# Ten of sixteen chunks of a transformer block's preparation moved into its attention loop

### What is the reference?

```python
xn = _layernorm(x, axis=-1)
x = x + attention(xn) + ffn(xn)
# attention: softmax over a causal window of 32, heads of 8, then Wo
# ffn, with x the normalised rows, 8192 x 128:
logits = x @ w_router.T                       # 16 experts
_, top_idx = jax.lax.top_k(logits, 1)
scores = jax.nn.sigmoid(logits) * one_hot(top_idx)
expert_out = expert[top_idx](scores * x)      # silu(gate) * up, then down
shared = jax.nn.silu(x @ w_gate.T) * (x @ w_up.T) @ w_down.T
out = shared + expert_out
```

### What was edited?

Six chunks are prepared ahead of attention in place of 16. Chunk 6 + n is prepared in batch n (n from 0 to 9): its statistics and scaling on VectorE one batch earlier, its turn after item 4 and its logits after item 9 of batch n, both through the shared banks. The routing moves from batches 0 to 3 to batches 10 to 13. The scatters, with the loads of the experts' weights, start in pair 7 and go two per pair; their rows come from the input by a DMA, since the resident rows have by then been added to. The first stage's instructions and loads are also put in another order: q's and k's weights are waited for apart from the others, and the first six inputs of the last chunks go behind the first stacks.

```diff
+FIRST_CHUNKS = 6
+PREP_AT, LOGIT_AT = 4, 9
+EARLY_X = 10
-ROUTE_AT = [(0, 1), (0, 3), ... (3, 12), (3, 15)]
-RANK_AT = (0, 15)
+ROUTE_AT = [(10, 1), (10, 3), ... (13, 12), (13, 15)]
+RANK_AT = (10, 15)
+SCATTERS_FROM = 7
...
+    if FIRST_CHUNKS + n < PAIRS and j in (PREP_AT, LOGIT_AT):
+        uses.append(("prep" if j == PREP_AT else "logit", FIRST_CHUNKS + n, 0))
...
@@ sync
-            for i in (0, 1):
-                sp.wait_ge(xnT_stored[i], 16)
-                load_xnT(i, plain)
-            sp.wait_ge(stacks_masked, 2)
-            stack_parts(0, plain)
-            stack_parts(1, plain)
+            for n in range(2):
+                sp.wait_ge(stacks_masked, n + 1)
+                stack_parts(n, plain)
+            for i in (0, 1):
+                load_xnT(i, plain)
+            for c in range(EARLY_X, PAIRS):
+                load_x(c)
+            stack_max(0, plain)
             sp.wait_ge(stacks_masked, SLOTS)
             stack_parts(2, plain)
-            stack_max(0, plain)
...
@@ gpsimd
+            def load_send(g):
+                if g >= 2:
+                    pool.wait_ge(sent[g % 2], 16 * PT * (g // 2))
+                pool.dma_start(send[:, g % 2, :, 0:D], x_by_chunk[g]).then_inc(send_loaded[g % 2], 16)
             def scatter(g):
...
+                if g + 1 < PAIRS:
+                    load_send(g + 1)
+                pool.wait_ge(send_loaded[b], 16 * (g // 2 + 1))
                 for k in range(PT):
                     t = g * PT + k
-                    nc.gpsimd.tensor_scalar(send[:, b, k, 0:D], x_res[:, t, :] if g >= 2 else send[:, b, k, 0:D],
+                    nc.gpsimd.tensor_scalar(send[:, b, k, 0:D], send[:, b, k, 0:D],
                                             send_scale[:, t:t + 1], send_shift[:, t:t + 1], ALU.mult, ALU.add)
...
             for i in range(PAIRS):
-                if i >= 2:
-                    scatter(i)
                 if i >= 1:
                     add_bo(i - 1)
-                if i == 1:
-                    scatter(0)
-                    scatter(1)
-                while next_expert < min(EXPERTS, 2 * (i - 1)):
+                for c in (FIRST_CHUNKS + 2 * i + 1, FIRST_CHUNKS + 2 * i + 2):
+                    if c < PAIRS:
+                        make_rstd(c)
+                while next_scatter < min(PAIRS, 2 * (i - SCATTERS_FROM + 1)):
+                    scatter(next_scatter)
+                    next_scatter += 1
...
+                while next_expert < min(EXPERTS, 2 * (i - SCATTERS_FROM + 1)):
                     load_expert(next_expert)
@@ scalar
+            def take_prep(c):
+                b = shared_wait_out(act, [("prep", c, 0), ("logit", c - 2, 0)], plain)
...
+                act.activation(chunkT[c % 2], shared_bank[b][:, :], ACT.Copy).then_inc(shared_used[b], 1)
+            def store_prep(c):
+                shared_wait_used(act, [("prep", c, 0)], plain)
+                act.dma_start(xnT_dram[c], chunkT[c % 2]).then_inc(xnT_stored[c % 2], 16)
@@ tensor
+            def turn_late(c):
+                b = shared_open(pe, ("prep", c, 0), plain)
+                pe.wait_ge(xn_by_vector, c - FIRST_CHUNKS + 1)
+                for k in range(PT):
+                    last = nc.tensor.transpose(shared_bank[b][:, k * P:(k + 1) * P], xn[c % 2][:, k, :], ident)
+                last.then_inc(shared_out[b], 1)
+            def route_late(c):
+                b = shared_open(pe, ("logit", c, 0), plain, after=[("prep", c, 0)])
+                for k in range(PT):
+                    last = nc.tensor.matmul(shared_bank[b][:, k * E:(k + 1) * E], chunkT[c % 2][:, k * P:(k + 1) * P],
+                                            wr_sb[:, :], start=True, stop=True)
+                last.then_inc(shared_out[b], 1)
...
-            pe.wait_ge(experts_loaded, 32)
+            pe.wait_ge(experts_loaded, 16 * 2 * EXPERTS)
@@ vector
+                    if FIRST_CHUNKS + n + 1 < PAIRS:
+                        if j == LOGIT_AT:
+                            take_stats(FIRST_CHUNKS + n + 1)
+                        if j == ITEMS - 1:
+                            norm(FIRST_CHUNKS + n + 1)
```

More of the change, by code:

```diff
@@ L59 @@
 ROWS_Q, ROWS_K = 120, 123
-MASKS_AT, FIRST_SPLIT_AT, SECOND_SPLIT_AT, REST_MASKS_AT = 3, 5, 9, 11
-FIRST_AT, SECOND_AT = 13, 15
+FIRST_CHUNKS = 6
+PREP_AT, LOGIT_AT = 4, 9
+EARLY_X = 10
 K_ITEM = [(0, 0, 160), (128, 128, 128)]
@@ L83 @@
 ODD = {0: ("gate", 0), 1: ("up", 0), 11: ("gate", 1), 13: ("up", 1)}
-ROUTE_AT = [(0, 1), (0, 3), (0, 5), (0, 7), (0, 11), (0, 13), (1, 4), (1, 6), (1, 7), (1, 8), (1, 13),
-            (2, 1), (2, 3), (2, 7), (2, 11), (2, 13), (3, 4), (3, 7), (3, 12), (3, 15)]
-RANK_AT = (0, 15)
+ROUTE_AT = [(10, 1), (10, 3), (10, 5), (10, 7), (10, 11), (10, 13), (11, 4), (11, 6), (11, 7), (11, 8), (11, 13),
+            (12, 1), (12, 3), (12, 7), (12, 11), (12, 13), (13, 4), (13, 7), (13, 12), (13, 15)]
+RANK_AT = (10, 15)
+SCATTERS_FROM = 7
 FIRST_USES = [("v", 0, 0), ("v", 0, 1), ("gate", 0, 0), ("up", 0, 0), ("gate", 0, 1), ("up", 0, 1)]
@@ L265, in build @@
         x_loaded = [sem(f"x_loaded{b}") for b in range(4)]
-        const_loaded, weights_loaded = sem("const_loaded"), sem("weights_loaded")
+        const_loaded, qk_loaded, wr_loaded, weights_loaded = (
+            sem(n) for n in ("const_loaded", "qk_loaded", "wr_loaded", "weights_loaded"))
         masks_loaded, stacks_masked = sem("masks_loaded"), sem("stacks_masked")
@@ L271, in build @@
         xn_done, xn_turned, xnT_done = sem("xn_done"), sem("xn_turned"), sem("xnT_done")
-        att_cleared = sem("att_cleared")
+        att_cleared, xn_by_vector = sem("att_cleared"), sem("xn_by_vector")
         xnT_stored = [sem(f"xnT_stored{b}") for b in range(2)]
@@ L277, in build @@
         dve_own, pool_own = sem("dve_own"), sem("pool_own")
-        send_made = sem("send_made")
+        send_loaded = [sem(f"send_loaded{b}") for b in range(2)]
         sent = [sem(f"sent{b}") for b in range(2)]
@@ L351, in load_x @@
                 sp.dma_start(x_res[:, c * PT:c * PT + PT, :], x_by_chunk[c]).then_inc(x_loaded[c % 4], 16)
-            for c in range(PAIRS):
+            for c in range(EARLY_X):
                 load_x(c)
             def load_xnT(i, step):
+                sp.wait_ge(xnT_stored[i % 2], 16 * (i // 2 + 1))
                 if i >= 2:
@@ L381, in store_rest @@
                 sp.dma_start(out_by_chunk[i], x_res[:, i * PT:i * PT + PT, :]).then_inc(out_stored, 16)
+            for n in range(2):
+                sp.wait_ge(stacks_masked, n + 1)
+                stack_parts(n, plain)
             for i in (0, 1):
-                sp.wait_ge(xnT_stored[i], 16)
                 load_xnT(i, plain)
-            sp.wait_ge(stacks_masked, 2)
-            stack_parts(0, plain)
-            stack_parts(1, plain)
+            for c in range(EARLY_X, PAIRS):
+                load_x(c)
+            stack_max(0, plain)
             sp.wait_ge(stacks_masked, SLOTS)
             stack_parts(2, plain)
-            stack_max(0, plain)
-            for b in range(2):
-                sp.wait_ge(xnT_stored[b], 16 * (PAIRS // 2))
             stack_max(1, plain)
@@ L437, in _, with make_rstd @@
             own.link(nc.gpsimd.memset(neg_half[:, :], -0.5))
-            for c in range(PAIRS):
+            def make_rstd(c):
                 t = slice(c * PT, c * PT + PT)
@@ L447, in _ @@
                 nc.gpsimd.tensor_tensor(shift[:, t], neg_mean[:, t], rstd[:, t], ALU.mult).then_inc(rstd_done, 1)
+            for c in range(FIRST_CHUNKS):
+                make_rstd(c)
             for b in range(2):
@@ L451, in _ @@
                 nc.gpsimd.memset(v_sb[b][:, :, :, :, DH:DH + 1], 1.0).then_inc(v_zeroed, 1)
-            for g in range(2):
-                nc.gpsimd.tensor_copy(send[:, g, :, 0:D], x_res[:, g * PT:g * PT + PT, :]).then_inc(send_made, 1)
+            make_rstd(FIRST_CHUNKS)
+            def load_send(g):
+                if g >= 2:
+                    pool.wait_ge(sent[g % 2], 16 * PT * (g // 2))
+                pool.dma_start(send[:, g % 2, :, 0:D], x_by_chunk[g]).then_inc(send_loaded[g % 2], 16)
             def scatter(g):
@@ L461, in scatter @@
                     pool.wait_ge(routed, 1)
-                    pool.wait_ge(send_made, 2)
-                if g >= 2:
-                    pool.wait_ge(sent[b], 16 * PT * (g // 2))
+                    load_send(0)
+                if g + 1 < PAIRS:
+                    load_send(g + 1)
+                pool.wait_ge(send_loaded[b], 16 * (g // 2 + 1))
                 for k in range(PT):
                     t = g * PT + k
-                    nc.gpsimd.tensor_scalar(send[:, b, k, 0:D], x_res[:, t, :] if g >= 2 else send[:, b, k, 0:D],
+                    nc.gpsimd.tensor_scalar(send[:, b, k, 0:D], send[:, b, k, 0:D],
                                             send_scale[:, t:t + 1], send_shift[:, t:t + 1], ALU.mult, ALU.add)
[L469 to L475, removed]
```

(156 more changed lines are left out.)

### What did one profiled run look like?

One profiled execution on the slowest core, in us unless ns is written; L12 is line 12 of the kernel. 1 busy time (PEld: TensorE's weight loads), 2 busy tenths in 40 slices (PEclk: granted clock), 3 DMA queues, 4 the chain that ended last, 5 costly groups with the idle time before them and its releaser, 6 DMA issues.

```text
span 703.2 us, 23325 instructions
## 1 busy us (share of the span) xinstructions
PE 611.5 (87%) x9044; PEld 400.4 (57%) x9044; DVE 395.0 (56%) x1000; ACT 387.2 (55%) x1042; POOL 310.5 (44%) x351
## 2 busy tenths in 40 slices
PE   3667879899969999999999999999998999999960
PEld 2456635566645567556565665665654666665540
DVE  4763377886453655546646655655522666666540
ACT  4665245556545565665656656656664555555530
POOL 4645000107852351632615403404300688888885
PEclk9755589999989999999999999999999999999995
DMA  9554079344655456555455363363302355545430
GB/s 266 163 134 119 34 186 219 77 94 90 150 132 113 93 111 128 121 120 111 107 110 128 83 116 80 78 126 80 76 23 63 57 75 69 73 65 73 66 35 0
DMA packets 113452, 71.06 MB, mean 101 GB/s; under 512 B 9728, under 2 KB 106624, under 8 KB 113344
## 3 DMA queue, kind: packets, MB, share of 16 engines
q1 hardware_dynamic: 82512, 43.69, 29.5%
q0 software_dynamic: 15696, 15.10, 12.4%
q10 hardware_dynamic: 15136, 10.78, 5.8%
HBM read 21.26 MB, written 23.36 MB: 63 GB/s over the span
## 4 chain that ended last, share of the span: by engine, by line
PE 49%; DMA 10%; issue 7%; POOL 5%; DVE 3%; SPq 3%; ACT 2%; POOLq 0%; DVEq 0%; ACTq 0%
PE bank L776 9%; PE bank L755 8%; PE bank L728 7%; PE bank L922 6%; DMA out<-stack 5%; DMA stack<-parts 5%; PE bank L742 4%; PE bank L911 3%; PE bank L806 3%; POOL out L516 2%; SPq L371 2%; PE bank L803 2%; PE bank L904 2%; PE bank L721 1%; POOL sorted_keep L478 1%
## 5 line engine op out<-in xcount | busy, mean ns | idle before, releaser
L606 ACT ACTIVATE probs<-bank 128x320 f32<-128x320 f32 (+1 forms) x512 | 194.9, 412 | 131.4 <-PE bank L755 123.5
L755 PE MATMUL bank<-stack 123*128 123x160 bf16 (+1 forms) x1024 | 134.1, 230 | 15.7 <-ACT probs L606 13.7
L486 POOL TENSOR_TENSOR x_res<-x_res,bo_sb 128x512 f32<-128x512 f32 x16 | 21.2, 1327 | 282.7 <-DVE x_res L1110 282.7
L755 PEld LDWEIGHTS bank<-stack 123*128 123x128 bf16 x1024 | 76.0, 98 | 112.0 <-issue 53.8
L516 POOL DMA_INDIRECT out<-stack x80 | 124.4, 1555 | 26.9 <-issue 17.1
L1079 DVE TENSOR_REDUCE neg_max<-bank 128x8 f32<-128x512 f32 x128 | 87.6, 688 | 71.1 <-PE bank L742 70.2
L776 PE MATMUL bank<-probs,v_sb 128*18 128x160 f32 (+1 forms) x2048 | 114.2, 295 | 0.1
L922 PE MATMUL bank<-gu_sb,stack 128*128 x160 | 82.2, 596 | 0.3 <-ACT stack L661 0.3
L478 POOL DMA_INDIRECT sorted_keep<-send,slot x64 | 67.7, 1058 | 27.5 <-issue 14.6
L742 PE MATMUL bank<-stack 120*32 120x64 bf16 x4096 | 62.2, 197 | 2.9 <-issue 1.4
L742 PEld LDWEIGHTS bank<-stack 120*32 120x32 bf16 x4096 | 58.0, 98 | 7.1 <-issue 1.9
(11 more groups left out here) (131 smaller groups left out, 993.4 us busy)
## 6 DMA issues: line engine op xcount, KB each, us to landing
stack<-parts SPq DMA_DIRECT2D x180, 128.0 KB
sorted_keep<-blank ACTq DMA_DIRECT2D x10, 528.0 KB, 7.7
stack<-sorted_keep SPq DMA_DIRECT2D x80, 66.0 KB, 2.0
x_res<-in_x SPq DMA_DIRECT2D x16, 256.0 KB, 4.8
xnT_keep<-dn_sb ACTq DMA_DIRECT2D x16, 256.0 KB, 3.9
xnT<-xnT_keep SPq DMA_DIRECT2D x16, 256.0 KB, 2.6
gu_sb<-in_wgu POOLq DMA_DIRECT2D x16, 256.0 KB, 3.3
out<-x_res SPq DMA_DIRECT2D x15, 256.0 KB, 7.1
```

The costliest lines, as they stand in the source:

```text
L606: act.activation(probs[:, j % 4, :, 0:width], second_bank[j % 2][:, :].rearrange("p (u w) -> p u w", u=2)[:, :, 0:width], ACT.Exp).then_in ...
L755: last = nc.tensor.matmul(second_bank[j % 2][:, u * 256:u * 256 + width], stack[n % SLOTS][0:ROWS_K, h, 1, k0:k0 + P], stack[n % SLOTS][0: ...
```

### How long did it take before?

| | before |
|---|---|
| time, median of 3 runs | 706.63 us (703.09 to 707.53) |
| the profiled execution, its time / its span | 705.01 us / 703.2 us |
| TensorE busy | 611.5 us (87%) |
| VectorE busy | 395.0 us (56%) |
| ScalarE busy | 387.2 us (55%) |
| GpSimd busy | 310.5 us (44%) |
| TensorE on the chain that ended last | 49% of the span |
| DMA on that chain | 10% of the span |

### Did it help?

Change in run time: -3.0%.

The changed kernel took 685.19 us (median of 4 runs, 682.02 to 687.20) against 706.52 us for the kernel before (median of 4 runs beside it): a ratio of 0.9699, 95% interval 0.9657 to 0.9742. That is 3.0% or 21.3 us faster, inside the stated range. The forecast was 12 us. The profiled execution took 682.02 us, its span is 680.2 us; the spans differ by 23.0 us. Ratios and intervals leave out slow runs, those more than 1.5% above the fastest of the same kernel.

What follows compares the result with a forecast made beforehand. TensorE was taken to set the pace in attention, after a first stage held by 16 chunks. Removing 31 us there and adding 19 us in attention gives -12: 706.6 becomes about 695 us, range 683 to 709.

Steps and rivals of the forecast that it cites:

- forecast 31 us shorter: First stage: with six chunks ahead of attention, batch 0 starts at about 57 us in place of 88.9, 31 us removed.
- forecast 33: First stage: the first scores follow the stack loads and come at 33 us, in place of 65.47 us.
- where 5 were put: First stage: stack loads leave some 5 us earlier, because q and k no longer wait for all weights.
- forecast 23 to 25: From first scores to batch 0: maxima, gates and values keep a similar 23 to 25 us.
- the 19 us put on the ten chunks inside attention: Inside attention: the ten late chunks add 16 us of TensorE work plus 3 us for hand-overs.
- is about 94% busy and sets the pace: Inside attention: TensorE is about 94% busy and sets the pace; VectorE and ScalarE, about 55% busy, have room.
- 3 us for hand-overs through the shared banks: Inside attention: the ten chunks' additional hand-overs through the shared banks add 3 us.
- The 16 us: Inside attention: four turns at 0.66 us and a chunk's logits at 0.96 us, 1.6 us a batch, 16 us in all.
- Routing moves at equal cost: Attention: moving the routing to later batches neither adds nor saves time.
- it should just finish with attention: Second half of attention: GpSimd, scattering 16 chunks at two a pair, should just finish when attention ends.
- the rival of a GpSimd that runs 36 us late: From pair 7: 16 us scatters take 288 us where 252 remain; expert tiles 36 us late, about 730 us; slower-side chance 0.15.
- 21 and a few more: GpSimd from pair 7: two scatters, sums and expert loads need some 21 of a pair's 29 us, waits a few more.

### Why was the prediction right in sign and range, and short in size?

The main cause of the measured gain is that the first stage lost ten of its 16 chunks: batch 0 starts at 54.1 us in place of 88.9. With those ten chunks put back ahead of attention, and the rest of the change kept, batch 0 started at 82.5 us and the kernel took 703.61 us, 0.65% below the kernel before (by the ratio of the two) where the whole change gives 3.0%. So the chunks are 28.4 us of the 34.8 at the front, and the new order of the first stage the other 6.4.

- The first stage: forecast 31 us shorter, measured 34.8. The reading was right: before, the first scores stood behind chunk 13 in TensorE's program order although their stacks had long been loaded; after, they start as the loads land, at 29.2 us (forecast 33). The loads left 9.9 us earlier where 5 were put, 18.83 us in place of 28.75. From the first scores to batch 0 it takes 24.9 us (forecast 23 to 25).
- The step that failed is the 19 us put on the ten chunks inside attention: 1.6 us of TensorE a batch because TensorE "is about 94% busy and sets the pace" there, and 3 us for hand-overs through the shared banks. Against the run with the chunks put back ahead, batches 0 to 9 are 11.0 us longer. The reading of the pace was off for these batches, as three windows show (length in us; busy us and instructions of TensorE, its weight loads, VectorE, ScalarE and GpSimd; granted clock, DMA share, GB/s), first the kernel before, then the one with the chunks put back ahead, then the changed kernel:

```profile
89.00:245.80 156.80, 137.69 (x2521) 85.63 (x2518) 103.40 (x225) 85.34 (x219) 50.89 (x70) 0.92 0.58 129
```

```profile
83.00:227.50 144.50, 130.99 (x2518) 83.15 (x2514) 79.49 (x179) 84.55 (x219) 5.08 (x4) 0.96 0.54 113
```

```profile
54.50:209.90 155.40, 144.21 (x2636) 96.23 (x2634) 99.07 (x287) 91.96 (x238) 19.12 (x40) 0.97 0.57 122
```

TensorE was 88% busy there in the kernel before; about 94 to 96% holds for later batches. With the chunks it was busy 13.2 us longer (144.21 against 130.99) and idle 2.3 us less (11.2 against 13.5): part of the chunks went into waits that were there anyway, and no further 3 us for hand-overs showed. The 16 us were somewhat high too: they add up rows of 0.66 and 0.96 us, but inside attention each next row starts earlier, and a chunk takes 1.36 us from start to start. How much the waits absorb differs from batch to batch: in batches 6 and 7 the chunks cost 3.2 us a pair (13.98 + 15.63 us against 12.60 + 13.86), in batch 4 nothing (13.98 us against 14.14).
- Also left out of the sum: what leaves batches 0 to 9. The routing, the first scatters and part of the weights' loads were there before. Without them and without the late chunks these batches take 144.5 us, where the kernel before took 156.8: 12.3 us relief, a little more than the chunks' 11.0. Of these, 6.7 us are TensorE's busy time for the same work (137.69 against 130.99), at a mean granted clock of 0.92 against 0.96, and the rest its waits. That is why ten more chunks left the stage at 155.5 us.
- "Routing moves at equal cost" and "it should just finish with attention" were half of the story. GpSimd's last scatter is issued at 499.3 us and the last weights at 502.2, within attention, as forecast, and the rival of a GpSimd that runs 36 us late did not come. It was closer than the sum had it: GpSimd's work for a pair took 28.0 us (from one addition of the bias at 309.40 us to the next at 337.41), not 21 and a few more, with a wait of 5.2 to 6.4 us for the scatter before in seven of the eight pairs. And the scatters are not free where they run. With the scatters left out, batches 14 to 27 took 187.8 us, with them 199.8. Against the kernel before, the later batches lose 4.6 us in 10 to 13 and 8.9 in 14 to 27, 13.5 in all: about the 12.3 us given back earlier. The moved work nearly kept its price and changed its place.

The spans add up: -34.8 from the first stage, +11.0 for the chunks, -12.3 and +13.5 for the moved routing, scatters and weights, -0.4 after them: -23.0 us. The forecast sum, -31 + 19 = -12, left out the two terms that nearly cancel and was wrong by 8 us on the one for the chunks and by 4 on the first stage.

How a scatter costs time off TensorE's path is seen in two places. ScalarE's wait for stack loads before it writes the next q was 11.0 us in batches 14 to 27, and 5.3 us with the scatters left out (the even batches, where it stands, are 5.3 us shorter in all); and four of GpSimd's scalings took 3.59 us beside VectorE's split of q and k, 1.75 us away from it. The Trainium skill, page "DMA: Bandwidth & Descriptors", section "Queues, rings and completion order", says that each DMA engine takes turns between the queues that have work for it, packet by packet. The halved wait agrees with that; no run here shows the turns themselves. Taking away one piece of the scatter's work did not make this stage shorter: with the loads of the scatters' rows left out it took 204.6 us, with the scaling left out 210.1, and ScalarE's waits for the stack loads rose to 15.2 and 15.0 us. Most of that loss is TensorE's busy time at a lower granted clock (187.92 us at 0.97 and 191.06 at 0.96, against 183.36 at 1.00), and the kernel with the ten chunks put back ahead lost 4.6 us in the same batches with nothing changed there. So these two runs do not price their pieces; that the next scatter, issued at another time, collides more with the stack loads is argued, not shown. With the experts' weights loaded last the batches took 203.6 us, no less than with them, so the weights are not needed for the loss.

What stays open: the size of the effect of GpSimd's work on VectorE's split, the routing's own price in batches 10 to 13, which was not measured apart, and the relief in batches 0 to 9 split by routing, scatters and weights. A run without the late turns and logits spread from 676.12 to 690.03 us, too far apart to compare, though its batches 0 to 9 took 147.2 us, 8.3 less. The stage lengths come from one trace a kernel, and the changed kernel's is of its fastest run, with a granted clock of 1.00 throughout batches 14 to 27.

### What carries over to other kernels?

Preparation that fills a first stage one chunk after the other is worth moving into the main loop even where the loop's TensorE is 91% busy (130.99 of 144.50 us here without the chunks), if only the first chunks are needed to start: here 28.4 us came off the front for 11.0 us in the loop. Read how busy the engine is in the very batches that take the work, not over the whole loop, and price pipelined work from the start of one row to the start of the next. Cost what leaves a stage along with what enters it: work that is moved takes its stalls along: here 12.3 us left the early batches and 13.5 us came to the later ones. A transfer that no engine waits for can still cost the critical path when it delays another transfer that one does wait for, so look for the wait that grows in the stage it moves to.

### What did the runs show that was not expected?

- The same turn and logits cost 2.64 us a chunk ahead of attention and 1.36 us inside it, from start to start. In the run with the chunks put back ahead TensorE was busy 66% of 28 to 47 us (12.55 of 19.00) and 93% of 47 to 75 us, both at a granted clock of 0.50, the 1.2 GHz level; in batches 2 to 9 of the changed kernel, where it was 96% busy, the granted clock was 1.00, the 2.4 GHz level. That is nearly the ratio of the two prices (1.94), so the clock explains most of why a chunk costs less inside attention.
- Leaving GpSimd's 64 scalings out (39.6 us of its time) did not make the kernel faster: 689.79 us (687.65 to 693.77) against 685.19 (682.02 to 687.20).
- A stall of TensorE can be paid for twice. With the scalings left out it waited 4.08 us for probabilities that came late, until 399.58 us, and from 398.4 to 405.2 us its granted clock was 0.50; a pair of its matmuls that takes 1.06 us at a granted clock of 1.00 took 1.99 us there. Not every such wait had this sequel: in the same batches the changed kernel waited up to 2.61 us at a stretch, at a granted clock of 1.00 throughout.
